# Frames of a tile loaded half a tile sooner in SyncE's program

**Trace summary.** One profiled execution on the slowest core, in us unless ns is written; L12 is line 12 of the kernel. 1 busy time (PEld: TensorE's weight loads), 2 busy tenths in 40 slices (PEclk: granted clock), 3 DMA queues, 4 the chain that ended last, 5 costly groups with the idle time before them and its releaser, 6 DMA issues. The chain is left out here.

```text
span 7664.4 us, 270488 instructions
## 1 busy us (share of the span) xinstructions
PE 6017.9 (79%) x110960; PEld 5269.7 (69%) x110960; DVE 4309.5 (56%) x8175; ACT 4626.2 (60%) x12586; POOL 4136.6 (54%) x1564
## 2 busy tenths in 40 slices
PE   8889788787688777787876887874777766778999
PEld 6777677666676666676666776673666665667888
DVE  2222277776676776676775777764455544543222
ACT  4444466666566666666665666665776666665444
POOL 0000078887488887488884788882455444441000
PEclk9999999898899988899888998886888888888999
DMA  2222322322322222322223223213001101000000
GB/s 44 47 47 45 104 50 44 95 68 39 102 50 66 68 67 40 104 52 63 68 69 96 49 47 93 68 38 123 18 19 41 42 13 39 16 13 16 17 20 10
DMA packets 778799, 404.41 MB, mean 53 GB/s; under 512 B 687242, under 2 KB 728468, under 8 KB 772116
## 3 DMA queue, kind: packets, MB, share of 16 engines
q1 hardware_dynamic: 777620, 387.35, 21.1%
HBM read 188.07 MB, written 178.19 MB: 48 GB/s over the span
## 5 line engine op out<-in xcount | busy, mean ns | idle before, releaser
L317 DVE TENSOR_REDUCE sums<-prod 128x64 f32<-128x4288 f32 (+31 forms) x640 | 1950.6, 3048 | 746.7 <-issue 468.9
L1568 PE MATMUL ffn_up<-ffn_x2T,ffn_w 128*128 128x256 f32 x3200 | 888.5, 419 | 398.9 <-ACT ffn_hid L1622 396.6
L290 POOL TENSOR_TENSOR prod<-SA,expo 128x3840 f32<-128x3840 f32 x160 | 1152.6, 7204 | 0.0
L290 POOL TENSOR_TENSOR prod<-KU,expo 128x3840 f32<-128x3840 f32 x160 | 1152.3, 7202 | 0.0
L1622 ACT ACTIVATE ffn_hid<-ffn_up,ffn_b 128x256 f32<-128x256 f32 x1600 | 690.9, 472 | 613.2 <-PE ffn_up L1568 605.1
L764 PE MATMUL xps<-X,PQ 64*64 64x64 f32 x20480 | 898.5, 231 | 119.0 <-ACT PQ L1131 88.3
L1568 PEld LDWEIGHTS ffn_up<-ffn_x2T,ffn_w 128*128 128x128 f32 x3200 | 595.9, 206 | 553.9 <-ACT ffn_hid L1622 479.4
L791 PE MATMUL ring<-PQ 64*64 64x64 f32 x20480 | 899.5, 227 | 96.5 <-ACT kqT L1116 71.1
L275 POOL TENSOR_TENSOR prod<-KU,expo 128x576 f32<-128x576 f32 (+11 forms) x240 | 708.0, 2964 | 490.5 <-ACT expo L379 490.0
L1579 PEld LDWEIGHTS ffn_dn<-ffn_w,ffn_hid 128*128 128x128 f32 x6400 | 900.6, 218 | 90.9 <-ACT ffn_hid L1622 48.8
L1579 PE MATMUL ffn_dn<-ffn_w,ffn_hid 128*128 128x128 f32 x6400 | 904.5, 302 | 52.5 <-ACT ffn_hid L1622 45.6
(11 more groups left out here) (126 smaller groups left out, 10580.8 us busy)
## 6 DMA issues: line engine op xcount, KB each, us to landing
s_scratch<-level SPq DMA_DIRECT2D x640, 128.0 KB, 2.7
SA<-s_scratch SPq DMA_DIRECT2D x20, 2048.0 KB, 14.5
KU<-s_scratch SPq DMA_DIRECT2D x20, 2048.0 KB, 9.5
rk_scratch<-soft SPq DMA_DIRECT2D x160, 128.0 KB, 2.6
rkrow<-soft SPq DMA_DIRECT2D x80, 256.0 KB, 2.4
u_scratch<-X SPq DMA_DIRECT2D x160, 128.0 KB, 2.7
z_scratch<-zrow SPq DMA_DIRECT2D x160, 128.0 KB, 2.7
h_scratch<-Z SPq DMA_DIRECT2D x80, 256.0 KB, 2.9
```

What stands on the lines that cost most here:

```text
L290: pool.tensor_tensor(self.value_columns(g, t, m, D), self.state_of(g, t)[:, m:D, :], self.expo[g][:, m:D].unsqueeze(2).to_broadcast([P, D ...
L317: dve.tensor_reduce(self.sums[g][:, t % 2, :], self.value_columns(g, t, 0, columns(t)).rearrange("p s d -> p d s"), AX_X, ALU.add).then_in ...
L1568: pe.matmul(up[slot][:, 0:T], w1[:, e, f * P:(f + 1) * P], x2T[par][:], start=True, stop=True)\
```

**Timings so far.**

- time, median of 3 (lowest to highest): 7672.96 us (7669.35 to 7677.0)
- the profiled execution: its time / its span: 7666.26 us / 7664.4 us
- mean granted TensorE clock: 0.885
- busy: TensorE / its weight load: 6017.9 us (79%) / 5269.7 us (69%)
- busy: VectorE: 4309.5 us (56%)
- busy: ScalarE: 4626.2 us (60%)
- busy: GpSimd: 4136.6 us (54%)
- `frames<-in_frames`: loads, size, median issue to landing: 80, 96.0 KB, 2.7 us

**Computes.**

```python
h = mdct(x)                                            # frames * w @ Wm: (64, 158, 128)
h = h + attn(layernorm(h))
h = h + ffn(layernorm(h))

def attn(x):                                           # 64 steps, 158 frames as batch, 8 heads, D = 64
    q, k, v, rk, rv, beta, rbeta = split((layernorm(x) * ln_gamma + ln_beta) @ W_slow.T)
    # scan 1, over 64 steps: W += beta (v - W k) k^T;  z = W q
    # scan 2, over 64 steps: qh = softmax(h); R += rbeta (rv - R rk) rk^T;  h = z + R qh
    return x + hs @ W_out.T
```

**Patch.**

`load_frames` for a tile moves from the head of the body in which TensorE uses it to the body before, directly behind `store_res`. Tile 2's frames are loaded in the prologue. The wait in `load_frames(j)`, for the frame products of tile j-1, stays as it is, and so does the size of the load.

```diff
@@ prologue of SyncE
                 store_rk(0)
                 keep_rk(0)
                 store_res(1)
+                load_frames(2)
 
             def body(i, rest, ln, x, k):
-                if ln is not None:
-                    load_frames(ln)
                 if rest is not None:
                     store_rk(rest)
                 if ln is not None:
                     store_res(ln)
+                    if not (isinstance(ln, int) and ln + 1 >= TILES):
+                        load_frames(ln + 1)
                 sp.wait_ge(x_ok, 12 * i + 12)
```

**After the run.** The kernel now needs 1.1% less time.

| | before | after |
|---|---|---|
| time, median (lowest to highest) | 7671.16 us (7668.93 to 7677.0, 4 runs) | 7591.86 us (7576.01 to 7599.01, 4 runs) |
| the profiled execution: its time / its span | 7666.26 / 7664.4 us | 7576.01 / 7574.2 us |
| mean granted TensorE clock | 0.885 | 0.891 |

The ratio is 0.9893, with a 95% interval of 0.9875 to 0.991: the change makes the kernel 1.07% faster, 79.3 us by the medians. The profiled execution after is the fastest of its four, so the two traces lie 90.2 us apart, more than the medians do. A second set of four runs of the changed kernel, further down, gave 7584.42 us.

The account below looks back on a forecast made before the run. The prediction took the five engines to go in step, so time when TensorE, VectorE and ScalarE stood together lay on the path. Four boundary waits of VectorE, 61.1 us in sum, gave 7,673 - 61 = 7,612 us, range 7,592 to 7,636 us.

Parts of the forecast that it names:

- Main cause: At each new pair of groups, SyncE's bulk loads ahead of the frames make TensorE, VectorE and ScalarE stand, on the path.
- Price of a boundary by VectorE's wait: At the four pair boundaries, VectorE's waits at its statistics count as the gain: 16.1, 15.0, 15.5 and 14.5 us, 61.1 in sum.
- The small waits elsewhere: TensorE's waits for frames away from the boundaries, some 2 to 4 us each, have no VectorE wait behind them: nothing counted.
- Half a tile sooner: At the last pair boundary, frames went out at 4175.64 us though their buffer had been free for half a tile.
- Given back: Behind a boundary, the recurrence runs 15 us sooner and needs its bulk loads for step 8 and later sooner; little expected.
- The rival, a lower clock: TensorE without pauses gets less clock than 0.885; 1.5% more on 6,018 busy us is 90 us, 7,702 us; slower 0.02.

**Why the prediction came out as it did.**

The forecast was 7,612 us, with a range of 7,592 to 7,636 us; measured was 7591.86 us, just below the range, then 7584.42 us in a second set of runs, from 7671.16 and 7672.52 us. The direction and the main cause were right; the gain, forecast as 61 us, was 79 to 88 us.

**Main cause, right.** Before each new pair of groups SyncE issued the recurrence's bulk loads ahead of the frames, and TensorE, ScalarE and VectorE all stood until the frames had come through: in 14 us of the last boundary TensorE was busy 0.19 us, the other three not at all. With only the loads behind the four boundaries put ahead of the bulk loads, the kernel took 7605.4 us instead of 7672.5 us: 67.1 us (55 to 81 us by its interval). This is the larger part of the gain.

**Price of a boundary by VectorE's wait, the shortest of three, nearly right.** VectorE's waits for the frame products, 14.5 to 16.1 us, gave 61.1 us for the four; the boundary tiles became 64.7 to 66.3 us shorter in the two traces of the change, and 65.6 us with the boundary loads moved alone. TensorE's own waits for the frames there, 23.3 + 18.8 + 18.1 + 21.4 = 81.6 us, would have been too much. That this sum lies near the total gain is chance: the run with the boundary loads alone shows it. Where the 1 us or so per boundary above VectorE's wait comes from was not traced; in times of whole kernels it is within the scatter.

**The small waits elsewhere, counted as nothing: the step that failed.** The prediction said that TensorE's waits of 2 to 4 us for frames inside a pair "have no wait of VectorE behind them, so I count nothing". At the statistics, the one consumer of the frame product that was looked at, there was indeed next to none: 0.5 and 1.1 us in two tiles. TensorE's own small waits came to 20.3 us in nine tiles. Where the largest, 4.2 us, was followed, there was no wait at the statistics at all, but TensorE's delay passed to ScalarE's next copy of the powers (4.3 us), from there to the recurrence's products behind it in ScalarE's program, and to VectorE at its large sum, a line with nothing of frames in it (6.2 us of waits in that tile before, 1.8 us after). With only the loads inside the pairs moved, the kernel took 7654.1 us, 18.4 us less than before (12 to 26 us by its interval). In its trace the tenth tiles of the four pairs were 15.3 us shorter and the thirteenth 8.6 us; the other tiles, with their scatter, were 6.3 us longer in sum. In these two tiles the frames stood behind the recurrence's loads of its next states, 2 MB each: where this was followed, they were issued 1.7 us behind the last of these and TensorE could start 14.1 us after their issue. So the term that was put at 0 us is worth 18.4 us. Added to the boundaries' 67.1 us this is 85.5 us, beside 88.1 us for the whole change in the same set.

**"Half a tile sooner" was more than is needed.** The prediction held against the kernel that the buffer had been free for half a tile. With the frames at the end of the body before, behind the stores of the levels but ahead of the recurrence's large loads, the kernel took 7578.9 us: all of the gain without the half tile. What counts is the place ahead of the large loads in SyncE's program. Of TensorE's 81.6 us at the boundaries 40.8 us passed before SyncE, still at its bulk issues, had issued the frames, and the other half behind the issue; what each of the two is worth alone no run shows.

**Given back, expected little: none was seen.** The prediction allowed for waits at the recurrence's loads for step 8 and later, which are needed sooner. The waits of neither trace have a row for them. VectorE's wait for a load at the start of a pair was 33.9 us in sum before and 37.3 and 36.8 us in two traces after; but with only the loads inside the pairs moved, which leaves the boundaries as they were, it was 36.8 us too, so this is no cost of the change that can be told from scatter.

**The rival, a lower clock, fell.** The mean granted clock was 0.885 in the profiled execution before (0.883 to 0.886 in 13 others) and 0.886 to 0.892 in the eight executions after, not lower.

**What to carry to other kernels.**

Where small loads and bulk loads leave from one engine's queue, put a small load whose buffer is free ahead of the bulk, whatever the tile it belongs to: that alone gave 67 us at four boundaries and 18 us at the loads inside the pairs. When engines run in step, price a wait by the time of a whole tile, measured from one milestone to the next, or follow it through all consumers of the engine that waits, and not only through the data it waits for. Where all engines stood together, as at these boundaries, the shortest of their waits (61.1 us in sum) was a fair first price of 67.1 us.

**What the runs showed of the hardware.**

How long a load of 96 KB took from issue to landing depended on what stood before it in the queue. The landing times of the 80 frame loads, before (the view of the tile `frames`):

```profile
DMA to landing us min/median/max: 1.9/2.7/15.2
```

and after:

```profile
DMA to landing us min/median/max: 1.9/2.1/5.5
```

The Trainium skill's page "DMA: Bandwidth & Descriptors", section "Queues, rings and completion order", says that each DMA engine takes the descriptors of a ring in order; it also warns that completion is not first-in-first-out. The frames of the last boundary landed 13.1 us after their issue, against a median of 2.7 us, and for 14 us behind it the queues moved 302 GB/s of mostly other loads; this agrees with the first. No run here tests the second. The eight loads of frames right behind the 2 MB state loads, at the tenth and thirteenth tile of each pair, took 13.8 to 15.2 us, the four behind the bulk loads of a boundary 12.7, 7.5, 7.1 and 13.1 us.

An issue itself took longer while the bulk loads were under way: SyncE's issues of `tailKU<-u_scratch` at the last boundary before rose from 0.38 us to 3.15 us. The bulk issues together ran from 4150.90 to 4175.35 us, and the frames' issue stood behind them.

In the 14 us in which all engines stood, the granted clock was 0.50, the lower of TensorE's two levels (1.2 of 2.4 GHz), after TensorE had stopped at about 4167 us; in the matching 14 us after the change it was 0.88, with 10.33 us of TensorE busy. Behind the stall, from 4189 to 4195 us, it was still 0.61, and a group of 14 of the 64x64 matmuls took 1.00 us, against 0.57 us from 4194 us on at full clock. TensorE's wait of 4.2 us at the tenth tile of the last pair was followed by 5.4 us at 0.50 as well. But the tile behind the boundary has such a stretch after the change too (0.66 in the 9 us from 4121 us), so what the slower restart cost was not isolated.
